# Reordering the start of an eight-core scan kernel, with gates and B/C projections regrouped

**Profiler page.** One profiled execution on the slowest core, in us unless ns is written; L12 is line 12 of the kernel. 1 busy time (PEld: TensorE's weight loads), 2 busy tenths in 40 slices (PEclk: granted clock), 3 DMA queues, 4 the chain that ended last, 5 costly groups with the idle time before them and its releaser, 6 DMA issues.

```text
span 369.3 us, 5861 instructions; the slowest of 8 cores (364.5 to 369.3 us)
## 1 busy us (share of the span) xinstructions
PE 328.8 (89%) x2229; PEld 259.4 (70%) x2229; DVE 265.0 (72%) x436; ACT 237.7 (64%) x393; POOL 182.7 (49%) x98
## 2 busy tenths in 40 slices
PE   5699698999999899869989989988887979999895
PEld 1644346988787777757979989976755636777784
DVE  0388525987999999786988999954379637433765
ACT  1585538899999999884999899424337452132321
POOL 1151010699999999789999889801000001000032
PEclk9599989999999999998999999999999999899899
DMA  5930000311011111520241210001999000000000
GB/s 116 293 123 3 0 0 4 120 54 57 34 54 59 57 62 47 175 94 0 55 147 59 55 57 30 0 2 39 299 327 363 21 2 1 0 2 0 2 2 14
DMA packets 10971, 26.11 MB, mean 71 GB/s; under 512 B 2592, under 2 KB 3232, under 8 KB 10176
## 3 DMA queue, kind: packets, MB, share of 16 engines
q1 hardware_dynamic: 10656, 25.72, 22.0%
q10 hardware_dynamic: 288, 0.03, 0.1%
HBM read 25.55 MB, written 0.20 MB: 70 GB/s over the span
## 4 chain that ended last, share of the span: by engine, by line
PE 59%; DVE 17%; ACT 14%; issue 5%; DMA 3%; POOL 1%; POOLq 0%; SPq 0%; DVEq 0%
DVE st_ring L1719 8%; PE ps L699 7%; PE ps L723 7%; ACT sw L1270 4%; ACT dA_ring L1259 4%; PE ps L891 4%; PE ps L587 4%; PE ps L738 3%; PE ps L580 3%; PE ps L1066 3%; DMA wcol<-in_wcol_dram 3%; PE ps L626 2%; PE ps L539 2%; PE ps L697 2%; PE ps L1036 2%
## 5 line engine op out<-in xcount | busy, mean ns | idle before, releaser
L1520 POOL TENSOR_TENSOR st_ring<-st_ring,cbc 128x2048 f32<-128x2048 f32 x31 | 141.3, 4561 | 8.8 <-DVE st_ring L1719 6.7
L1270 ACT ACTIVATE sw<-uT,bct 128x512 f32<-128x512 f32 x120 | 85.4, 712 | 11.8 <-PE ps L699 10.0
L1259 ACT ACTIVATE dA_ring<-dt_,aneg 128x512 f32<-128x512 f32 x128 | 90.4, 710 | 0.0
L699 PE MATMUL ps<-ident,sw 128*128 128x128 f32 x480 | 74.2, 278 | 7.0 <-DVE st_ring L1719 4.9
L1719 DVE TENSOR_TENSOR_SCAN st_ring<-dA_ring,carry,ps 128x512 f32<-128x512 f32 x64 | 77.5, 1266 | 3.6 <-ACT dA_ring L1259 2.1
L1719 DVE TENSOR_TENSOR_SCAN st_ring<-dA_ring,ps 128x512 f32<-128x512 f32 x64 | 73.4, 1203 | 3.3 <-ACT dA_ring L1259 1.2
L723 PE MATMUL ps<-ident,st_ring 128*128 128x128 f32 x512 | 74.5, 274 | 0.2 <-POOL st_ring L1520 0.2
L699 PEld LDWEIGHTS ps<-ident,sw 128*128 128x128 f32 x480 | 54.8, 142 | 14.4 <-DVE st_ring L1719 7.0
L723 PEld LDWEIGHTS ps<-ident,st_ring 128*128 128x128 f32 x512 | 60.2, 143 | 5.3 <-issue 4.2
L1566 POOL TENSOR_TENSOR g<-hT,g 128x512 f16<-128x512 f32 (+1 forms) x6 | 6.7, 1118 | 46.4 <-DVE g L2047 46.4
L1557 POOL TENSOR_TENSOR ks<-kk,wkt 128x512 f32<-128x512 f32 x1 | 1.6, 1576 | 54.1 <-ACT wkt L1398 54.1
(11 more groups left out here) (326 smaller groups left out, 496.9 us busy)
## 6 DMA issues: line engine op xcount, KB each, us to landing
cbc<-c_rows SPq DMA_DIRECT2D x32, 256.0 KB, 3.1
w<-in_w_dram SPq DMA_DIRECT2D x3, 1600.0 KB, 23.4
x<-in_x_dram SPq DMA_DIRECT2D x2, 512.0 KB, 9.9
wmix<-in_win_dram SPq DMA_DIRECT2D x2, 512.0 KB, 11.3
wg<-in_wg_dram SPq DMA_DIRECT2D x1, 1024.0 KB, 9.6
wu<-in_wu_dram SPq DMA_DIRECT2D x1, 1024.0 KB, 12.5
wd<-in_wd_dram SPq DMA_DIRECT2D x1, 1024.0 KB, 15.5
dt_<-in_wcol_dram SPq DMA_DIRECT2D x1, 768.0 KB, 6.3
```

What stands on the lines that cost most here:

```text
L699: last = nc.tensor.transpose(dst, sw[:, k % 2, c, j * P:(j + 1) * P], ident[:])
L1259: A(dA_ring[:, i % (2 * EC), :], dt_[:, j, half(th)], ACT.Exp, scale=aneg[:, n, j:j + 1])\
L1270: ins = A(sw[:, k % 2, c, :], uT[:, th * HC + c, :], ACT.Copy, scale=bct[:, th * HC + c, n:n + 1])
L1520: tt(states, states, over(cbc[:, k % RING, :].unsqueeze(1), [P, EC, HT]), ALU.mult).then_inc(s["cmul_done"], 1)
```

**Old kernel.**

| what | value |
|---|---|
| time, median of 3 runs | 371.84 us |
| the profiled execution's own time | 371.09 us |
| its span on the slowest core (core 5) | 369.3 us |
| spans of all cores | 364.5 to 369.3 us |
| PE busy | 328.8 us (89%) |
| DVE busy | 265.0 us (72%) |
| ACT busy | 237.7 us (64%) |
| POOL busy | 182.7 us (49%) |

**Computes.**

```python
x = layernorm(x) * (1 + scale) + shift
h, gate = split(x @ in_proj_w.T)              # 1024 x 512 each
h = silu(causal_conv(h, taps=4) + conv_b)
dt, B, C = split(h @ x_proj_w.T, [128, 144])  # 128, 16 and 16 columns
dt = softplus(dt @ dt_proj_w.T + dt_proj_b)
A = -exp(A_log)
s[t] = s[t-1] * exp(dt[t] * A) + dt[t] * h[t] * B[t]   # per channel and state
y = (s * C).sum(states) + h * D
y = y * silu(gate)
out = y @ out_proj_w.T
```

**Patch.**

- TensorE's filler matmuls ahead of the first real work grow from 14 to 32, and two later fillers go.
- ScalarE modulates the first half's first block ahead of the two small instructions on A_log; it normalises two of the four late chunks of the first layer norm, which GpSimd did; taps, modulation and silu stand in another order.
- TensorE computes the second half's input projection in one piece, after the first block of the low-rank projection. B and C of a half are computed after the low-rank projection as 32 rows by 512 tokens; C is stored from these rows, and only B is transposed to tokens. Before, both were computed by tokens, and C was transposed back to rows.
- ScalarE hands on the low rank of the first half ahead of the last two silu.
- Gate chunks stand at eight tiles of one list, six in the first half of the scans and two in the second; VectorE finishes each two tiles after its projection instead of at the same tile. The other lists of tiles move with them.
- The skip term's first matmul of a chunk starts the bank, in place of a clearing matmul.

```diff
-LATE_C = 14
+LATE_B = 14
 GATES = 17
-EARLY_GATE = 20, 24, 28, 32
-LATE_U = 40, 44, 48, 52
-LATE_GATE = 66, 70, 74, 78
-EARLY_Y = 83, 86, 89, 92
-EARLY_OUT = 95, 96, 103, 104
-X_TILES = 100, 108
-COLUMNS = 110
+GATE_TILES = 20, 25, 30, 50, 55, 60, 66, 71
+LATE_U = 34, 38, 42, 46
+GATES_BEFORE_U = 3
+EARLY_Y = 82, 85, 88, 91
+EARLY_OUT = 94, 96, 100, 102
+X_TILES = 98, 104
+COLUMNS = 106
 U_BANKS = 4, 7, 6, 7
...
-        c_sb = xn[0:NS, 0:HC, :].rearrange("p c d -> p (c d)")
+        bc_sb = xn[0:2 * NS, 0:HC, :].rearrange("p c d -> p (c d)")
...
-                sp.wait_ge(s["bc_out"], 2 * th + 2)
-                sp.dma_start(c_rows[:, cols], c_sb[:, cols]).then_inc(s["c_stored"], 16)
+                sp.wait_ge(s["bc_out"], 2 * th + 1)
+                sp.dma_start(c_rows[:, cols], bc_sb[NS:, cols]).then_inc(s["c_stored"], 16)
...
-            keep_warm(14, 0)
+            keep_warm(32, 0)
             pe.wait_ge(s["c_silu"], 1)
             pe.wait_ge(s["ld_mod0"], 16)
             for n in range(2 * KC):
                 last = mod_column(7, [wcol0[:, k, :] for k in range(KC)], n, 0, n)
             last.then_inc(s["mod_mm"], 1)
-            keep_warm(2, 0)
             pe.wait_ge(s["ld_ident"], 16)
             ln_transpose(0, 0, 0)
...
-            def bc_by_tokens(th, j, b):
+            def bc_by_rows(th, j, b):
+                return mm(ps[0:2 * NS, b, :], wx[:, j, R0:], hc[:, j, half(th)], start=j == 0, stop=j == EC - 1)
+
+
+            def b_transpose(th, b):
+                pe.wait_ge(s["bc_out"], 2 * th + 1)
                 for c in range(HC):
                     tokens = slice((th * HC + c) * P, (th * HC + c + 1) * P)
-                    last = mm(ps[:, b, c * 2 * NS:(c + 1) * 2 * NS], hc[:, j, tokens], wx[:, j, R0:],
-                              start=j == 0 and c == 0, stop=j == EC - 1 and c == HC - 1)
-                return last
-
-
-            def c_transpose(th, b):
-                pe.wait_ge(s["bc_out"], 2 * th + 1)
-                for c in range(HC):
-                    last = nc.tensor.transpose(ps[0:NS, b, c * P:(c + 1) * P], bct[:, th * HC + c, NS:], ident[:])
+                    last = nc.tensor.transpose(ps[:, b, c * NS:(c + 1) * NS], bc_sb[0:NS, tokens], ident[0:NS, 0:NS])
                 last.then_inc(s["bc_mm"], 1)
 
 
             def dt_proj(th, j):
                 if th == 0 and j == EC - 1:
-                    pe.wait_ge(s["bc_out"], 1)
+                    pe.wait_ge(s["bc_out"], 2)
...
             pe.wait_ge(s["ld_mix"], 32)
+            pe.wait_ge(s["hc_ready"], 1)
+            low_rank(0, 0, 4)
             for j in range(EC):
+                late_in_proj(j)
+            for j in range(1, EC):
                 pe.wait_ge(s["hc_ready"], j + 1)
                 last = low_rank(0, j, 4)
-                if j == EC - 1:
-                    last.then_inc(s["x_mm"], 1)
-                if j == 1:
-                    bc_by_tokens(0, 0, 5)
-                if j >= 1:
-                    last = bc_by_tokens(0, j, 5)
-                if j == 0:
-                    late_in_proj(0)
-                    late_in_proj(1)
-                if j == 1:
-                    late_in_proj(2)
-                    late_in_proj(3)
+            last.then_inc(s["x_mm"], 1)
+            for j in range(EC):
+                last = bc_by_rows(0, j, 5)
             last.then_inc(s["bc_mm"], 1)
             pe.wait_ge(s["dtr_ready"], 1)
-            for j in range(EC):
-                dt_proj(0, j)
+            dt_proj(0, 0)
+            dt_proj(0, 1)
+            b_transpose(0, 5)
+            dt_proj(0, 2)
+            dt_proj(0, 3)
 
 
             def early_u(j):
@@ -670,11 +666,11 @@
                 last = low_rank(1, j, 0)
             last.then_inc(s["x_mm"], 1)
             early_u(0)
-            c_transpose(0, 1)
-            early_u(1)
             pe.wait_ge(s["dtr_ready"], 2)
             for j in range(EC):
                 dt_proj(1, j)
+                if j == 1:
+                    early_u(1)
...
-                clear(c)
                 tokens = slice((th * HC + c) * P, (th * HC + c + 1) * P)
                 for j in range(EC):
-                    mm(ps[:, c, j * P:(j + 1) * P], hc[:, j, tokens], skip[:, j, :], start=False, stop=False)
+                    mm(ps[:, c, j * P:(j + 1) * P], hc[:, j, tokens], skip[:, j, :], start=j == 0, stop=False)
...
-                if i in EARLY_GATE:
-                    c = EARLY_GATE.index(i)
-                    if c:
-                        pe.wait_ge(s["gate_out"], c)
-                    else:
+                if i in GATE_TILES:
+                    c = GATE_TILES.index(i)
+                    if c == 0:
                         pe.wait_ge(s["ld_wing"], 16)
                         pe.wait_ge(s["gate_raw"], 1)
+                    elif c == GATES_BEFORE_U:
+                        pe.wait_ge(s["uT_sb"], 2 * EC)
+                    else:
+                        pe.wait_ge(s["gate_out"], c)
                     gate_proj(c, 7)
...
-                    last = bc_by_tokens(1, j, 7)
+                    last = bc_by_rows(1, j, 7)
                     if j == EC - 1:
                         last.then_inc(s["bc_mm"], 1)
-                if i == LATE_C:
-                    c_transpose(1, 7)
+                if i == LATE_B:
+                    b_transpose(1, 7)
...
-                if i in LATE_GATE:
-                    c = LATE_GATE.index(i)
-                    if c:
-                        pe.wait_ge(s["gate_out"], HC + c)
-                    else:
-                        pe.wait_ge(s["uT_sb"], 2 * EC)
-                    gate_proj(HC + c, 7)
...
+            modulate(0, 0, 0, 0, 1, 0, range(1))
             act.wait_ge(s["ld_alog"], 16)
             then(A(alog[:], alog[:], ACT.Exp))
             then(nc.scalar.mul(aneg[:], alog[:], -1.0))
-            modulate(0, 0, 0, 0, 1, 0, range(1))
             nc.scalar.preload_act_table_set("sqrt_and_others")
-            ln_root(0, 1)
             act.wait_ge(s["ld_small"], 16)
             last_tap(0, 0)
+            ln_root(0, 1)
+            act.wait_ge(s["ln_scale"], 2)
+            for c in range(HC, HC + HC // 2):
+                A(xn[:, c, :], x[:, c, :], ACT.Identity, scale=rs[:, c:c + 1], bias=nmr[:, c:c + 1])\
+                    .then_inc(s["ln_late"], 1)
+            last_tap(0, 1)
+            last_tap(0, 2)
             nc.scalar.preload_act_table_set("silu_and_others")
-            last_tap(0, 1)
             conv_silu(0, 0)
-            last_tap(0, 2)
+            modulate(0, 1, 0, 0, 1, 0)
             last_tap(0, 3)
             conv_silu(0, 1)
-            modulate(0, 1, 0, 0, 1, 0)
+            last_tap(1, 0)
             conv_silu(0, 2)
-            last_tap(1, 0)
+            last_tap(1, 1)
             conv_silu(0, 3)
-            last_tap(1, 1)
+            last_tap(1, 2)
             conv_silu(1, 0)
-            last_tap(1, 2)
+            last_tap(1, 3)
             conv_silu(1, 1)
-            last_tap(1, 3)
-            conv_silu(1, 2)
-            conv_silu(1, 3)
-            nc.scalar.preload_act_table_set("softplus")
...
             low_rank_out(0, 4)
-            bc_out(0, 5)
-            for j in range(EC):
+            conv_silu(1, 2)
+            conv_silu(1, 3)
+            rows_out(0, 5)
+            nc.scalar.preload_act_table_set("softplus")
+            softplus(0, 0)
+            b_out(0, 5)
+            for j in range(1, EC):
                 softplus(0, j)
...
-            for c in range(HC, TC):
+            for c in range(HC + HC // 2, TC):
...
-            V.reciprocal(rs[:, HC:TC], sd[:, HC:TC]).then_inc(s["ln_scale"], 1)
+            then(V.reciprocal(rs[:, HC:TC], sd[:, HC:TC]))
+            V.scalar_tensor_tensor(nmr[:, HC:TC], mv[:, HC:TC, 0], -1.0, rs[:, HC:TC], ALU.mult, ALU.mult)\
+                .then_inc(s["ln_scale"], 1)
...
+            scaled_input(0)
+            dve.wait_ge(s["bc_out"], 2)
             V.tensor_tensor(db[:, 0], over(ident[:].unsqueeze(1), [P, HC, P]), over(bct[:, 0:HC, 0:1], [P, HC, P]), ALU.mult)\
                 .then_inc(s["u_ready"], 1)
-            scaled_input(0)
             scaled_input(1)
...
-                if i in EARLY_GATE:
-                    gate_out(EARLY_GATE.index(i))
-                if i in LATE_GATE:
-                    gate_out(HC + LATE_GATE.index(i))
+                if i - 2 in GATE_TILES:
+                    gate_out(GATE_TILES.index(i - 2))
```

More of the change, by code:

```diff
@@ L108, in adaln_two_layers @@
         past = sbt(ctx, "past", [P, TAPS - 1, EC, TAPS - 1])
-        bct = sbt(ctx, "bct", [P, TC, 2 * NS])
+        bct = sbt(ctx, "bct", [P, TC, NS])
         carry = sbt(ctx, "carry", [P, NS, EC])
@@ L302, in adaln_two_layers @@
             "pool_step": "Pool",
-            "constants_set": "Pool: 4 ones, zeros, epsilons; 5 conditioning spread over columns; 9 late chunks of the first layernorm",
```

(44 more changed lines are left out.)

**Outcome.** The kernel now needs 2.8% less time.

The changed kernel took 359.51, 361.66 and 362.32 us, the kernel before 371.23 us (the median of four, 370.08 to 373.15 us). The ratio is 0.9724 (95% interval 0.965 to 0.9797): 2.8% faster, about 361.0 us. It is 356.65 us for the changed kernel.

A forecast was written before the change was run, and what follows sets the result against it. Up to the first scan, one chain across the engines was taken to bound the kernel, with TensorE at half clock where it matters. Gains of 7.5 + 2.5 = 10 us took 371.8 to 361.8 us, range 357 to 367.

The forecast's parts named there:

- the 7.5 us forecast: Start of the kernel: the first scan starts some 7.5 us earlier, from 3.5 us at the modulation and 4 us later.
- The clock at the start: Before the first scan: 32 fillers raise TensorE's clock before weights land; columns and transposes save 1.8 + 0.9, dropped fillers 0.9: 3.5 us.
- dt's first projection: Before the first scan: most of this 5.40 us runs while VectorE convolves the second half, taking 4 us off the chain.
- B and C by rows: Before the first scan: regrouping B and C costs TensorE about the same as before.
- The gates: In the scans: finishing two tiles later removes VectorE's 5.9 us tanh wait; two gates moved forward cost about 3; net 2.5 us.
- The other side, 375 us: Whole kernel slower (0.04): clock gains nothing, second half's convolution ends the chain, two more first-half gates cost 5.9 less 2.5 us.

**Why the prediction was right, and where its steps failed.**

361.8 us was forecast and about 361.0 us measured (ratio 0.9724, 0.965 to 0.9797). The main cause is the start: on core 1 the first scan begins at 53.3 us instead of 61.8, which is 8.5 of the 10.4 us that this core gained; the scans give 3.6 us, and the unchanged end took 1.7 us more there. Over the eight cores the median start of the first scan went from 60.0 to 52.4 us, close to the 7.5 us forecast. The sum came out, but two of its terms did so in part by luck, as below.

**The clock at the start: right in mechanism, and in size on the cores where the clock had fallen.** The forecast was 3.5 us from fillers that hold TensorE's clock up until the modulation columns. On core 1 the stretch from the first column to the input projection fell from 7.20 to 3.92 us, and with the old fillers put back alone the first scan came 3.3 us later and the granted clock of 9 to 20 us was 0.54 again, after 4.29 us in which TensorE had waited for its weights. The columns took 3.55 us at the low clock and 1.92 us at the high one. The Trainium skill, "TensorE: Matmul & The Clock Gate", Part 1, gives the clock two levels, 1.2 and 2.4 GHz; the trace agrees, with a ratio of 1.85 between these two times. What the forecast did not see: the weights land at another time on each core. Where they landed at 8.81 us the clock was still up with the old fillers, and the new ones gained nothing. Put back, the old fillers cost the median core 2.15 us. Nor do the new fillers hold the clock on every core: in the kernel with the gates finished at the tile of their projection, which keeps the new fillers, the weights landed at 11.07 and 11.30 us on two cores, and the clock of 9 to 20 us was 0.84 there.

**dt's first projection: about right in size, wrong in reason.** The forecast took 4 of its 5.40 us off the chain, since most of it would run while VectorE still convolves. It does not: on core 1 the convolutions end at 37.0 us, the projection starts at 38.03 us, and all of it stays on the chain, 1.91 + 1.91 us. What went is TensorE's waiting ahead of it, and the low clock that followed. Before, TensorE stood nearly idle (0.48 us busy from 42 to 45 us on core 5) until the convolution, silu, a table load and the copy of the low rank were through, and then projected at a reduced clock (0.72 over 45 to 51 us). Now it is busy 12.00 of 12 us from 32 to 44 us at a granted clock of 1.00. That shortened the way from the second half's input projection to dt by 3.2 us. The way from dt to the first scan became 1.8 us shorter on core 1 and 1.1 on core 5, most of it the projection itself: from its start to the low rank behind it 5.92 us passed on core 1 before, and 4.07 do now. Handing on the low rank late again gave back 1.6 us of the 3.2, TensorE's old order alone 0.6, and 0.4 behind dt. Both at once were not run, so how the rest splits is open. It is not shown either that the wait alone lowered the clock in the kernel before, as B and C by tokens stood ahead of it there: with the low rank handed on late but B and C by rows, TensorE waited 1.53 us and the clock held.

**B and C by rows: the step holds, with a side effect.** The forecast held that the regrouping costs TensorE about the same: on the first half the matmuls took 3.65 us by tokens and take 3.62 by rows. With B and C by tokens again, the kernel took 361 us (360.89 to 361.16) and the median core span was 356.5 us against 356.65: the rows are not what gained. They cost 0.8 us in the first half of the scans, and they spare four of the eight cores a fall of the clock that made the first scan 1.5 us or more later.

**The gates: near in sum by luck, wrong in mechanism.** Forecast: finishing a gate two tiles later takes away VectorE's wait of 5.9 us for the tanh, two more gates cost the first half 3 us, net 2.5 (these two terms give 2.9). Measured: the scans gained 2.0 us against core 5 of before and 3.6 against core 1. The step that failed is that this wait is what the late gates cost. With the old lists of tiles put back and the late finish kept, the wait was gone and the second half still took 91.8 us on six cores, against 91.6 on the cores of before where the clock fell as often, once: TensorE waited 4.4 us instead, until VectorE had finished the gate before. With the new lists the second half takes 86.9 us. So the moved lists, two gates out of the second half and the other work between tiles with them, gain 4.9 us there (the lists were not tried one by one), and ScalarE's wait for TensorE fell from 9.5 to 6.3 us. Of the 4.9 us 1.7 go with the clock: with the old lists it averaged 0.72 over 159 to 165 us on those six cores, and 1.00 on the other two, whose second half took 90.1 us; with the new lists it is 1.00 on all eight. The late finish is worth 2.3 us with the new lists, 1.8 of it in the first half. The move itself costs the first half 0.9 us, not 3. The first half is 2.7 us longer than before: 0.9 are the moved gates and 0.8 are B and C by rows; about 1 us was not isolated.

**The other side, 375 us, did not come about:** it needed a clock that gains nothing and a convolution that still ends the chain, and both changed. ScalarE's other reorderings at the start and the skip term's first matmul were not put back alone.

**What to carry to other kernels.**

Look for the places where TensorE waits and is slow right after: a wait of a few microseconds can be paid twice, and work put into it (here fillers at the start, and projections in another order) can gain both. A wait of one engine for another is not its price: taking away VectorE's 5.9 us for the tanh alone gained nothing in the second half, since TensorE then waited 4.4 us in its place, while moving TensorE's work to other tiles gained 4.9 us there, and only putting back one part at a time told them apart. When cores of one kernel differ by a fixed step, compare their granted clock in that stretch first. Read a start that hangs on a transfer from several cores, since what gains on the core that gets its data last may gain nothing on the first.

**What the runs showed of the hardware that was not expected.**

- Behind short waits amid the scans TensorE's clock fell on some cores and not on others running the same code: with the old lists put back it averaged 0.72 over 159 to 165 us on six cores and 1.00 on two, and the second half took 91.8 us on the six and 90.1 on the two.
- TensorE's clock fell while the profile had TensorE busy throughout: with B and C by tokens, 3.65 us of matmuls with 32 columns each (busy 3.00 of 3.00 us from 34 to 37 us, clock 1.00) were followed by a granted clock of 0.52 from 38 to 40 us on core 0, and dt's matmuls took 3.42 us instead of 1.96. On core 1 the same code kept its clock, so the narrow matmuls alone do not decide it. With the same B and C as 512-column matmuls no core of the changed kernel showed it.
- The first modulation weights landed between 8.4 and 12.25 us on the eight cores of one execution of the kernel before, and the first scan followed between 57.4 and 62.0 us.
- Where the clock is the same, the halves of the scans repeat closely: the second half of the changed kernel took 86.9 us on all eight cores, so that a change of half a microsecond in it can be read from one trace.
